# Values projected beside the gate projection and kept in 32 bits, and a 1/64 and 63/64 split of the attention weights

### What does this kernel compute?

```python
h = relu(layernorm(x))
# first layer
attn_a = sigmoid(concatenate([adj @ h, h], axis=1) @ Wa.T + ba)
attn_b = sigmoid(concatenate([adj @ h, h], axis=1) @ Wb.T + bb)
v = h @ W_sa                                    # the values
s_left, s_right = v @ a_sa[0, :256], v @ a_sa[0, 256:]
scores = s_left[:, None] + s_right[None, :]
e = where(adj != 0, exp(-leaky_relu(scores, 0.01)), 0.0)
x_a = (e / (sum(e, axis=1) + 1e-05)) @ v
x_b = adj @ (h @ W_gcnb) + b_gcnb
x = x + sigmoid(attn_a * x_a + attn_b * x_b)
# second layer: masked softmax of (h @ edge_w) @ (h @ edge_w).T, node softmax, @ (h @ weight), + bias
```

### What was edited?

The values of pair p - 1 are projected right behind the y products of pair p, in two banks of their own. ScalarE copies each bank out in 32 bits (`v_keep`) into the memory where the input rows stood. The weights for the values are split with the first groups instead of the later ones. When `ghat` is known, the values are split tile by tile from the 32-bit copy: high = ghat * v on ScalarE, second = (64/63) * ghat * v - high on VectorE. The attention weights are split as w/64 and w - 63 * high, where before they were split as (1 - 1/64) * w and the rest. Exponentials and high parts that would overwrite values kept in the rings' memory wait for them. The first strip runs `near` for both tiles, then `attended` chunk by chunk.

```diff
@@ -27,7 +27,8 @@
 CROSS = 64.0
 KEEP = 1.0 - 1.0 / CROSS
 V_SCALE = 1.0 / 64.0
-TOP, LN_K = 1024.0, 6.931471805599453
+TOP, LN_K = 65536.0, 11.090354888959125
+FINE = 63.0
 G_SCALE, Q_SCALE = 2.0 ** -10, 2.0 ** -9
 LN_P = 8.317766166719343
 MASKED = 1.0e30
...
@@ -43,7 +44,7 @@
 WCOLS = 1032
 GROUPS = [(GC, 256), (SM, 6), (SA, 256), (WT, 256), (ED, 256), (ND, 1)]
 G_GC, G_SM, G_SA, G_WT, G_ED, G_ND = range(6)
-EARLY = 2
+EARLY = 3
 U_R, U_L = SM + 4, SM + 5
 
 V_HI, Y_HI, Y_LO, V_CROSS = range(4)
...
@@ -133,7 +135,9 @@
         x_ring = region(x0, 2 * XR * CJ * SW, F16).rearrange("p (r q j i) -> p r q j i", r=XR, q=2, i=SW)
 
         avec = region(w0 + (KC * WCOLS + 2 * D) * 4, 2 * D, F32)
-        xall = region(w0 + (KC * WCOLS + 4 * D) * 4, T * D, F32).rearrange("p (t d) -> p t d", t=T)
+        v_at = WR * W_BYTES + XR * X_BYTES - T * D * 4
+        assert v_at >= (KC * WCOLS + 4 * D) * 4
+        xall = region(w0 + v_at, T * D, F32).rearrange("p (t d) -> p t d", t=T)
         wall = region(w0, KC * WCOLS, F32).rearrange("p (k c) -> p k c", k=KC)
         scrap = region(w0 + KC * WCOLS * 4, 2 * D, F32).rearrange("p (q c) -> p q c", q=2)
 
...
@@ -220,7 +224,7 @@
             return wide[:, (p % 2) * 1024:(p % 2 + 1) * 1024].rearrange("p (u c) -> p u c", u=UT)
 
         def v_bank(p):
-            return V_BANKS[p % 3][:, :].rearrange("p (u d) -> p u d", u=UT)
+            return acc[4 + p % 2][:, :].rearrange("p (u d) -> p u d", u=UT)
 
         def split_product(psum, parts_l, parts_r):
 
...
@@ -243,10 +247,14 @@
         EXPS = [(0, 0, 5), (0, 5, 10), (0, 10, 19), (0, 19, 26), (1, 0, 10), (1, 10, 17), (1, 17, 26)]
 
         PAIRS = T // 2
-        LATE_HIGH = (6, 7, 8, 9)
-        V_BANKS = [acc[2], acc[3], acc[1]]
-
-        V_AT = {0: range(0, 3), 1: range(3, 6), 2: range(6, 10), 3: range(10, 13)}
+        LATE_HIGH = (6, 7, 8)
+
+        V_AT = {0: range(0, 8), 1: range(8, 14), 2: range(14, 20), 3: range(20, 26)}
+
+        def under(first, size):
+            return -(-(first + size - v_at) // (D * 4)) if first + size > v_at else 0
+        V_UNDER_W = [under(r * W_BYTES, W_BYTES) for r in range(WR)]
+        V_UNDER_X = [min(T, under(WR * W_BYTES + r * X_BYTES, X_BYTES)) for r in range(XR)]
         S_GROUPS = -(-T // 4)
 
         FIRST_OUT = {CPS * (s + 1) + 3: s for s in range(NS - 1)}
...
@@ -397,9 +405,12 @@
                 nc.scalar.activation(yv[:, 2 * p:2 * p + 2, Y_HI, 0:D], y_banks(p)[:, :, 0:D], ACT.Copy, scale=V_SCALE).then_inc(y_hi, 1)
                 nc.scalar.activation(smraw[:, 2 * p:2 * p + 2, :], y_banks(p)[:, :, D:D + 6], ACT.Copy, scale=V_SCALE).then_inc(y_hi, 1)
 
-            def v_high(p):
-                act.wait_ge(v_scaled, 2 * (p + 1))
-                nc.scalar.activation(yv[:, 2 * p:2 * p + 2, V_HI, 0:D], v_bank(p), ACT.Copy, scale=V_SCALE).then_inc(v_hi, 1)
+            def v_keep(p):
+                act.wait_ge(v_mm, p + 1)
+                nc.scalar.activation(xall[:, 2 * p:2 * p + 2, :], v_bank(p), ACT.Copy, scale=V_SCALE).then_inc(v_raw, 1)
+
+            def v_high(t):
+                nc.scalar.activation(yv[:, t, V_HI, 0:D], xall[:, t, :], ACT.Copy, scale=ghat[:, t:t + 1]).then_inc(v_hi, 1)
 
             def weight_high(g):
                 c, w = GROUPS[g]
...
@@ -415,10 +426,13 @@
             weight_high(G_SM)
             turned_high(0)
             turned_high(1)
+            weight_high(G_SA)
             for p in range(PAIRS):
                 y_high(p)
                 if p + 2 < PAIRS:
                     turned_high(p + 2)
+                if p >= 1:
+                    v_keep(p - 1)
                 if p in LATE_HIGH:
                     weight_high(EARLY + LATE_HIGH.index(p))
 
...
@@ -433,6 +447,8 @@
                 s, a, z = chunk(k)
                 if k >= WR:
                     act.wait_ge(part_lo, k - WR + 1)
+                elif V_UNDER_W[k]:
+                    act.wait_ge(v_lo, V_UNDER_W[k])
                 for j in range(a, z):
                     nc.scalar.activation(w_ring[:, k % WR, j - a, :], slb[:, s * SW:(s + 1) * SW], ACT.Exp,
                                          bias=bcol[:, j:j + 1], scale=-0.99).then_inc(exp_ok, 1)
...
@@ -442,7 +458,9 @@
                 act.wait_ge(mask_ok, k + 1)
                 if k >= XR:
                     act.wait_ge(chunk_done, k - XR + 1)
-                nc.scalar.activation(x_ring[:, k % XR, 0, 0:z - a], w_ring[:, k % WR, 0:z - a], ACT.Copy, scale=KEEP).then_inc(part_hi, 1)
+                else:
+                    act.wait_ge(v_lo, V_UNDER_X[k])
+                nc.scalar.activation(x_ring[:, k % XR, 0, 0:z - a], w_ring[:, k % WR, 0:z - a], ACT.Copy, scale=1.0 / (FINE + 1.0)).then_inc(part_hi, 1)
 
             def gate_tanh(i):
                 if i % UT == 0:
...
@@ -461,13 +479,18 @@
                 act.wait_ge(mix_in, i + 1)
                 nc.scalar.activation(mix[:, i % 2, :], mix[:, i % 2, :], ACT.Tanh, scale=0.25).then_inc(mix_out, 1)
 
+            v_keep(PAIRS - 1)
             act.wait_ge(w_split, len(GROUPS))
             spread(0)
-            act.wait_ge(gbk_ok, 1)
-            nc.scalar.activation(ghat[:, :], smt[:, :, 4], ACT.Exp, bias=gb0, scale=-0.01).then_inc(cols_ok, 1)
-            nc.scalar.activation(eps_col[:, :], smt[:, :, 5], ACT.Exp, bias=gbk, scale=0.01).then_inc(cols_ok, 1)
             act.wait_ge(bcol_ok, 1)
             act.wait_ge(slb_ok, 1)
+
+            def columns():
+
+                act.wait_ge(gbk_ok, 2)
+                nc.scalar.activation(ghat[:, :], smt[:, :, 4], ACT.Exp, bias=gb0, scale=-0.01).then_inc(cols_ok, 1)
+                nc.scalar.activation(eps_col[:, :], smt[:, :, 5], ACT.Exp, bias=gbk, scale=0.01).then_inc(cols_ok, 1)
+                act.wait_ge(cols_ok, 1)
             for k in range(NK + 4):
 
                 if 2 <= k < NK + 2:
...
@@ -488,14 +511,15 @@
                     act.wait_ge(norm_ok, len(X_PARTS) + 1 + s)
                     for i in tiles:
                         norm(i)
-                if k in V_AT:
-                    for p in V_AT[k]:
-                        v_high(p)
+                if k == 0:
+                    columns()
                 if k == 1:
                     spread(1)
-                if k == max(V_AT):
+                if k in V_AT:
+                    for t in V_AT[k]:
+                        v_high(t)
+                if k == 1:
                     act.wait_ge(g_mm, 1)
-                    act.wait_ge(v_lo, PAIRS)
                     nc.scalar.activation(g_hl[:, 0], acc[5][:, :].rearrange("p (m d) -> p m d", m=KC), ACT.Copy, scale=G_SCALE).then_inc(g_hi, 1)
                 if 2 <= k - 7 < S_GROUPS:
                     spread(k - 7)
...
@@ -698,8 +722,8 @@
 
                 s, a, z = chunk(k)
                 vec.wait_ge(part_hi, k + 1)
-                v.tensor_tensor(x_ring[:, k % XR, 1, 0:z - a], w_ring[:, k % WR, 0:z - a], x_ring[:, k % XR, 0, 0:z - a],
-                                ALU.subtract).then_inc(part_lo, 1)
+                v.scalar_tensor_tensor(out=x_ring[:, k % XR, 1, 0:z - a], in0=x_ring[:, k % XR, 0, 0:z - a], scalar=-FINE,
+                                       in1=w_ring[:, k % WR, 0:z - a], op0=ALU.mult, op1=ALU.add).then_inc(part_lo, 1)
 
             def cross(n):
 
...
@@ -733,17 +757,11 @@
                 v.scalar_tensor_tensor(out=yv[:, 2 * p:2 * p + 2, Y_LO, 0:D], in0=y_banks(p)[:, :, 0:D], scalar=V_SCALE,
                                        in1=yv[:, 2 * p:2 * p + 2, Y_HI, 0:D], op0=ALU.mult, op1=ALU.subtract).then_inc(y_lo, 1)
 
-            def v_scale(p):
-
-                vec.wait_ge(v_mm, p + 1)
-                for u in range(UT):
-                    v.tensor_scalar(v_bank(p)[:, u], v_bank(p)[:, u], ghat[:, 2 * p + u:2 * p + u + 1], None, ALU.mult).then_inc(v_scaled, 1)
-
-            def v_cross(p):
-
-                vec.wait_ge(v_hi, p + 1)
-                v.scalar_tensor_tensor(out=yv[:, 2 * p:2 * p + 2, V_CROSS, 0:D], in0=yv[:, 2 * p:2 * p + 2, V_HI, 0:D],
-                                       scalar=-(CROSS - 1.0), in1=v_bank(p), op0=ALU.mult, op1=ALU.add).then_inc(v_lo, 1)
+            def v_low(t):
+
+                vec.wait_ge(v_hi, t + 1)
+                v.scalar_tensor_tensor(out=yv[:, t, V_CROSS, 0:D], in0=xall[:, t, :], scalar=gb[:, t:t + 1],
+                                       in1=yv[:, t, V_HI, 0:D], op0=ALU.mult, op1=ALU.subtract).then_inc(v_lo, 1)
 
 
             first_rows, weights = x_stats(0), weight_steps()
...
@@ -925,14 +939,15 @@
                     live = False
                 if k in SECOND_OUT:
                     ending, live = strip_end(SECOND_OUT[k]), True
+                if k == 1:
+                    gate_columns()
                 if k in V_AT:
-                    for p in V_AT[k]:
-                        if p + 2 < PAIRS:
-                            v_scale(p + 2)
-                        v_cross(p)
-                if k == 0:
-                    gate_columns()
```

(80 more changed lines are left out.)

### What did one profiled run look like?

How to read it: one execution, slowest core, us unless ns; L and a number is a source line. 1 busy time by engine, 2 the same in 40 slices (tenths; PEclk the granted TensorE clock), 3 DMA queues, 4 the chain that set the end, 5 groups by cost and what they waited for, 6 DMA issues and landing times.

```text
span 497.5 us, 10447 instructions; the slowest of 8 cores (493.8 to 497.5 us)
## 1 busy us (share of the span) xinstructions
PE 445.5 (90%) x4059; PEld 382.4 (77%) x4059; DVE 429.9 (86%) x967; ACT 335.2 (67%) x648; POOL 80.8 (16%) x118
## 2 busy tenths in 40 slices
PE   8675787589799997999999999999999999984788
PEld 8564665478588886788888888888888888884665
DVE  1896865679989999599999999999999996889884
ACT  1241664329699888499898988898989833537480
POOL 0272200002030301010101110110110000439200
PEclk9987998899899999899999999999999999998799
DMA  7958000005454646355656465656556211800001
GB/s 187 259 78 119 0 2 1 1 1 72 67 80 82 101 80 104 49 103 86 106 86 114 87 93 104 86 107 95 103 86 110 41 44 52 244 22 3 2 0 36
DMA packets 31442, 38.47 MB, mean 77 GB/s; under 512 B 1920, under 2 KB 22304, under 8 KB 31392
## 3 DMA queue, kind: packets, MB, share of 16 engines
q0 software_dynamic: 9360, 22.16, 30.1%
q1 hardware_dynamic: 21264, 14.69, 10.7%
q10 hardware_dynamic: 768, 0.95, 0.8%
HBM read 56.11 MB, written 3.83 MB: 120 GB/s over the span
## 4 chain that ended last, share of the span: by engine, by line
PE 60%; DVE 28%; ACT 4%; issue 4%; DMA 3%; SPq 0%; DVEq 0%; ACTq 0%
PE acc L1202 24%; PE acc L1214 23%; DVE work L829 5%; PE acc L230 4%; PE acc L1330 4%; DMA work<-in_x 3%; DVE work L701 3%; DVE work L996 2%; DVE work L974 2%; DVE ht L684 1%; DVE stats L658 1%; DVE yv L745 1%; DVE acc L740 1%; ACT work L437 1%; DVE yv L733 1%
## 5 line engine op out<-in xcount | busy, mean ns | idle before, releaser
L1202 PE MATMUL acc<-yv,work 128*128 128x258 f16 x1352 | 173.7, 276 | 2.8 <-DVE mix L873 2.8
L1214 PE MATMUL acc<-yv,work 128*128 128x257 f16 x1352 | 169.4, 273 | 0.3 <-DVE ht L937 0.2
L1202 PEld LDWEIGHTS acc<-yv,work 128*128 128x128 f16 x1352 | 132.4, 98 | 23.1 <-DVE mix L873 3.1
L1214 PEld LDWEIGHTS acc<-yv,work 128*128 128x128 f16 x1352 | 131.4, 97 | 19.4 <-DVE ht L937 0.5
L437 ACT ACTIVATE work<-work,bcol 128x256 f32<-128x256 f32 x338 | 141.6, 498 | 6.2 <-DVE work L701 6.1
L829 DVE SCALAR_TENSOR_TENSOR work<-work 128x512 f32<-128x512 f32 (+2 forms) x179 | 116.0, 652 | 0.8 <-ACT work L437 0.8
L701 DVE TENSOR_TENSOR work<-work 128x1280 f16<-128x1280 f32 (+1 forms) x65 | 100.2, 1541 | 4.3 <-ACT work L445 4.3
L445 ACT ACTIVATE work<-work 128x1280 f16<-128x1280 f32 (+1 forms) x65 | 84.8, 1304 | 6.5 <-DVE work L829 6.5
L320 POOL DMA_DIRECT2D work<-in_strips x65 | 35.1, 540 | 293.4 <-PE acc L1214 286.2
L230 PE MATMUL acc<-whi,ht 128*128 128x256 f16 (+2 forms) x224 | 47.0, 296 | 16.6 <-DVE yv L745 13.0
L230 PEld LDWEIGHTS acc<-whi,ht 128*128 128x128 f16 (+1 forms) x224 | 23.5, 105 | 24.6 <-issue 15.9
(11 more groups left out here) (164 smaller groups left out, 560.4 us busy)
## 6 DMA issues: line engine op xcount, KB each, us to landing
work<-in_strips POOLq DMA_DIRECT2D x52, 320.0 KB, 5.0
work<-in_strips POOLq DMA_DIRECT2D x13, 384.0 KB, 5.1
xin<-in_x SPq DMA_DIRECT2D x13, 256.0 KB, 3.4
work<-h_rows SPq DMA_DIRECT2D x2, 1536.0 KB, 12.5
h_rows<-hparts SPq DMA_DIRECT2D x13, 128.0 KB, 1.8
work<-in_x SPq DMA_DIRECT2D x2, 768.0 KB, 15.1
work<-in_x SPq DMA_DIRECT2D x1, 1280.0 KB, 17.4
h_rows<-whi SPq DMA_DIRECT2D x7, 128.0 KB, 2.2
```

The costliest lines, as they stand in the source:

```text
L1202: nc.tensor.matmul(bank_a(i)[:, 0:D + 2], a_ring[:, k % AR, j - a, c], yv[:, j, (Y_HI, Y_LO)[q], :], start=(j == 0 and q == 0), stop=(j == ...
L1214: mm = nc.tensor.matmul(bank_w(i)[:, 0:D + 1], x_ring[:, k % XR, q, j - a, c], yv[:, j, (V_HI, V_CROSS)[q], 0:D + 1], start=(j == 0 and q ...
```

### What were the times without the change?

| | us |
|---|---|
| time, median of 3 runs | 500.45 (499.06 to 501.09) |
| profiled execution, its own time | 499.34 |
| span of its slowest core | 497.5 |
| TensorE matmuls busy | 445.5 (90%) |
| VectorE busy | 429.9 (86%) |
| ScalarE busy | 335.2 (67%) |
| GpSimd busy | 80.8 (16%) |

### What did the forecast say?

The prediction took TensorE's products near the first stretch's end, then the values' ring up to the first mix, then TensorE as bounds; -23 + 6.5 + 0.5 = -16 from 500.45 gave 484.5 us, range 478 to 491 us.

### What happened to the run time?

The kernel now needs 2.8% less time.

The changed kernel takes 486.84 us against 500.07 us for the one before in the same sitting, 13.2 us between the medians; the ratio is 0.9723 with a 95% interval of 0.9696 to 0.975, so the change is 2.8% faster. The profiled execution's slowest core spans 483.7 us, before 497.5 us. One execution at 508.74 us, with one die at a lower clock than the other, counts in the median of 486.84 us and is left out of the ratio.

The account below looks back on a forecast made before the run.

Parts of the forecast that it names:

- the main mechanism: First exponentials to first mix: removing the values' ring between TensorE, VectorE and ScalarE cuts 67.3 us to 44 us, saving 23 us.
- the cost in the first stretch: Up to about 62 us, rows turned and projected: 13 added value products, 17.5 us of TensorE, show 6 to 7 us.
- how many products hide in the first stretch: Earlier pairs wait for VectorE and hide their products; the last six or so, 1.8 us a pair becoming 3.0, show.
- TensorE is the limit to the end: After the first tile's mix, done at 131.76 us, TensorE was claimed to bound the rest of the kernel.
- the third early weight group: First stretch: splitting a third group of weights early adds under 1 us, entered as 0.5 in the sum.
- The new split of the weights costs nothing: Attention weights' split: the masks' new factor was claimed to cost the same passes.
- The strongest counter-case: All 17.5 us of products show in the first stretch, narrow passes leave only 15 us saved: 503 us; slower had chance 0.04.

### Why was the prediction right, and where three of its steps missed?

The forecast was 484.5 us (478 to 491), the measured time 486.84 us, 2.8% faster than before. The direction and the main mechanism held. That the number came so close is luck: the cost in the first stretch was 7.4 us larger than forecast, and a gain of 5.1 us that was not forecast at all nearly cancelled it. Without that gain the kernel takes 491.57 us, just past the range.

**The main cause: the stretch between the first exponentials and the first finished tile fell from 67.3 to 44.8 us.** Before, each bank of projected values went from TensorE to VectorE (times the column factor), to ScalarE (high part), to VectorE (second part) and only then back to TensorE; VectorE waited 14.8 us in that ring and worked 20.1 us for it. The forecast took away the waits, replaced the work by 11 us and came to 44 us. Measured were 44.8 us, with 10.6 us of passes. By VectorE's own account in the traces, of the 22.5 us saved 14.1 us are idle time (16.85 us before, 2.73 us now) and 8.4 us are work (50.44 us before, 42.04 us now): 9.5 us of passes over the values less, about 1 us of small passes more. Two runs bear on it. With VectorE's new pass over the values done twice, 13.3 us more on that engine, this stretch grew by 13.4 us and the kernel took 500.15 us: work added to VectorE there counts one for one. With the value products put back into this stretch, but kept in 32 bits so that a bank waits only for one ScalarE copy, the stretch was 53.3 us and the kernel took 482.08 us: 14.0 of the 22.5 us come without moving any of TensorE's work, 7.8 us of them as less work of VectorE and 6.1 us as less idle time.

**The step that missed: how many products hide in the first stretch.** The forecast had the earlier pairs hide seven of the 13 products, and the last six show 1.2 us each, 6 to 7 us in all. The first exponentials came 13.9 us later (78.3 us against 64.5). TensorE up to the end of its last product there, of the kernel before and then of the changed one (length, busy time of PE, PEld, DVE, ACT and POOL):

```profile
0.00:60.60 60.60, 44.64 (x446) 38.55 (x446) 42.47 (x146) 19.01 (x44) 19.62 (x42) 0.92 0.61 132
```

```profile
0.00:77.09 77.09, 63.82 (x604) 56.33 (x605) 44.35 (x151) 26.76 (x58) 19.65 (x42) 0.91 0.48 104
```

That end moved by 16.5 us, for 13 x 1.32 = 17.2 us of products. TensorE's idle time before it fell only from 16.0 to 13.3 us, so 2.7 us were hidden; its busy time grew by 19.2 us, 2.0 us more than the products' 17.2, as some of its work ran at the lower clock (the 24 matmuls from 48.8 us took 4.48 us and not 2.65). Three value products stand ahead of the late weights' largest values and scales, but TensorE's waits for these stayed as long as before, 2.9 + 3.0 = 5.9 us against 5.8. From 48.8 us until 77.1 us TensorE then works without a pause, 3.09 us a pair: 1.33 for y, 1.32 for the values, 0.44 for turning. What gave 2.6 us back lies behind the last product: 3.9 us of score columns and column factor passed there before the first exponentials, and 1.2 us now, since the columns are made while the last two products run and the column factor comes after the first exponentials. So the price of a product was nearly right, 1.2 against 1.32 us, and the count was wrong: of the 1.8 us between pairs of before, 1.33 + 0.44 = 1.77 us was already TensorE's work, and TensorE's idle time took up only 2.7 us in all. With only a third of each value product, the low terms left out, the first exponentials came at 70.7 us and the kernel took 479.45 us, which shows that TensorE's amount of work is the bound from 48 us to the last y product. The Trainium skill, "TensorE: Matmul & The Clock Gate", section "Back-to-back issue gap", gives N / 2.4 + 2.5 ns for isolated matmuls behind one another at full clock, 109 ns for 256 columns, and less at large N where each matmul brings its weights. Here each one brings its weights, and the trace has 12 in 1.32 us, 110 ns each: the isolated formula is the one that it agrees with.

**The term that was missing: the query product one chunk later.** The change also issues the product for the second layer's queries one chunk later, in a line that the diff as printed leaves out (`if k == Q_CHUNK - 6` became `if k == Q_CHUNK - 5`), and the forecast did not mention it. Before, TensorE waited 3.2 us for the turned rows, and the granted clock was 0.66 in the 5 us that followed, so that 12 matmuls took 3.13 us instead of 2.11. With this line alone in the kernel before, the time fell from 500.75 to 494.36 us; taken out of the changed kernel, it cost 4.7 us. In the traces everything behind the first mix is 5.1 us shorter. More than a third of the measured gain is this line and not the values: without it the change gives 9.1 us (491.57 us).

**A third step: "TensorE is the limit to the end".** In the kernel before, that was not so around the query product, where TensorE waited 3.2 us for VectorE, nor at the end: from 440 us on it was busy for 42.6 of 58 us. The first of the two is where the unforeseen gain lay.

**The sum.** Forecast -23 + 6.5 + 0.5 = -16 us. By the traces -22.5 + 13.9 - 5.1 = -13.7 us of span, and the span fell by 13.8 us. The half microsecond for the third early weight group cannot be told apart within the 13.9.

**The new split of the weights costs nothing**, as forecast: with the old split the changed kernel took 486.82 us (its sum of weights times values is then no longer the reference's), and VectorE's pass 1.54 us either way, though one is a subtraction of two streams and the other multiplies by a constant as well. The Trainium skill, "VectorE: DVE Perf Modes", section "The perf-mode tier table (the rule you actually need)", has 32-bit `tensor_tensor` at its lowest rate only. The trace fits it in that the subtraction, with one 32-bit stream, is no faster than the other form: both have a mean of 1539 ns.

**The strongest counter-case** was 503 us, with all 17.5 us of products showing and only 15 us saved. Its first half came close, 13.9 us; its second did not, as no pass over the values waited.

What stays open: whether putting only some of the value products into the first stretch beats 482.08 us, and what the new order of the first strip is worth by itself. Neither was tried. Nor was VectorE's saved work ever separated from the earlier release of the banks by a run; that division rests on the traces' busy and idle time.

### What carries over to other kernels?

Before moving work under another engine's pace, divide that pace into the engine's own busy time and waits: of 1.8 us a pair, 1.77 were TensorE's, and so the moved work showed nearly in full. Count the idle time into which moved work is to vanish over the whole stretch: here 2.7 us of it were used, for 17.2 us of products. A buffer ring that runs through three engines can release its bank at the first copy; here that, with the narrower passes that it allowed, brought 14 us, and moving the matmuls too gave up 4.8 us of the total again (486.84 against 482.08 us). Price each edit of a diff, the one-line reorderings too: one product issued a chunk later removed a 3.2 us wait and the slow clock behind it.

### What did the runs show of the hardware that was not expected?

A wait of 3.2 us on TensorE costs more than itself: behind it the 12 matmuls of the query product took 3.13 to 3.29 us instead of 2.11, and the next 10 matmuls 1.77 to 1.94 us instead of 1.11. In the kernel before the granted clock was 1.00 until 200 us and 0.50, the level of 1.2 GHz, from 201 to 204 us, so that the whole spot cost about 5 us. With all eight cores at work, the long stretch from 205 to 398 us of the kernel before was granted the full clock of 2.4 GHz throughout (1.00), with 10 matmuls of 257 columns in 1.10 us.

VectorE's passes over 256 elements follow each other every 0.41 us. Done twice for each tile, the second waiting for the first, the two took 0.92 us: the wait adds about 0.1 us to the two passes' 0.82.
